# Sandwich of a scan mixer and local attention on one core: group 0 goes first through the mixer and both norms, the norms of the others lie between the tile steps

**Profile.** How to read it: one execution, slowest core, us unless ns; L and a number is a source line. 1 busy time by engine, 2 the same in 40 slices (tenths; PEclk the granted TensorE clock), 3 DMA queues, 4 the chain that set the end, 5 groups by cost and what they waited for, 6 DMA issues and landing times.

```text
span 429.6 us, 11061 instructions
## 1 busy us (share of the span) xinstructions
PE 356.0 (83%) x3856; PEld 293.5 (68%) x3856; DVE 321.4 (75%) x755; ACT 274.8 (64%) x836; POOL 298.5 (69%) x247
## 2 busy tenths in 40 slices
PE   1574174999999999999999999999999989988781
PEld 1353163767778787878787887888788868766661
DVE  6889964688769767976797688678879878955653
ACT  2542253688767786867786788678867867764320
POOL 2200409889999889888998699869877988780222
PEclk9967558899999999999999999999999999998966
DMA  7700033321242105211511341133204220220110
GB/s 248 241 0 0 13 106 80 82 57 33 63 111 64 32 21 152 55 31 47 141 42 33 80 119 38 29 113 85 61 4 118 63 56 2 57 57 2 24 49 25
DMA packets 42373, 28.29 MB, mean 66 GB/s; under 512 B 21668, under 2 KB 36566, under 8 KB 42326
## 3 DMA queue, kind: packets, MB, share of 16 engines
q1 hardware_dynamic: 42325, 27.68, 24.5%
HBM read 13.51 MB, written 3.15 MB: 39 GB/s over the span
## 4 chain that ended last, share of the span: by engine, by line
PE 41%; DVE 21%; POOL 20%; issue 10%; ACT 5%; DMA 1%; POOLq 0%; DVEq 0%; ACTq 0%
POOL rn L508 7%; PE bank L727 5%; PE upper L709 5%; POOL rot L553 4%; PE bank L780 4%; DVE rot_sin L1172 4%; DVE rot_cos L1172 3%; POOL rot L542 3%; ACT probs L912 3%; PE bank L651 2%; DVE normed L1060 2%; PE bank L769 2%; PE bank L591 2%; PE upper L660 2%; PE bank L772 2%
## 5 line engine op out<-in xcount | busy, mean ns | idle before, releaser
L912 ACT ACTIVATE probs<-upper,neg_max 128x128 f32<-128x128 f32 x256 | 90.4, 369 | 48.5 <-DVE neg_max L1220 48.4
L508 POOL TENSOR_TENSOR rn<-floored,minus_half 128x16 f32<-128x16 f32 x32 | 93.7, 2929 | 2.7
L542 POOL TENSOR_TENSOR rot<-rot_cos,rot_sin 128x512 f32<-128x512 f32 x32 | 40.8, 1276 | 44.4 <-issue 23.1
L1220 DVE TENSOR_REDUCE neg_max<-upper 128x4 f32<-128x512 f32 x64 | 43.2, 685 | 27.4 <-PE upper L709 27.4
L553 POOL TENSOR_TENSOR rot<-rot,rn 128x1024 f32<-128x1024 f32 x32 | 60.9, 1903 | 2.5
L912 ACT ACTIVATION_READ_ACCUMULATOR probs<-upper,neg_max 128x1 f32 x256 | 53.0, 207 | 0.0
L591 PE MATMUL bank<-wqkv_hi,act_t_hi 128*128 128x512 f32 x96 | 43.4, 452 | 7.9 <-DVE act_t_lo L1158 2.8
L1172 DVE TENSOR_TENSOR rot_cos<-bank,tab 128x512 f32<-128x512 f32 x64 | 43.6, 681 | 1.7 <-PE bank L595 1.6
L1172 DVE TENSOR_TENSOR rot_sin<-bank,tab 128x512 f32<-128x512 f32 x64 | 43.5, 680 | 0.0
L543 POOL TENSOR_TENSOR rot<-rot_cos,rot_sin 128x512 f32<-128x512 f32 x32 | 41.0, 1281 | 0.0
L1179 DVE TENSOR_REDUCE ss<-sq 128x16 f32<-128x1024 f32 x32 | 38.7, 1210 | 2.4 <-ACT sq L953 2.3
(11 more groups left out here) (142 smaller groups left out, 865.7 us busy)
## 6 DMA issues: line engine op xcount, KB each, us to landing
v_mid<-v_tok SPq DMA_DIRECT2D x64, 128.0 KB, 2.3
tab_raw<-tables SPq DMA_DIRECT2D x8, 512.0 KB, 3.5
h_tok<-group_in SPq DMA_DIRECT2D x14, 128.0 KB, 3.3
x_res<-group_in SPq DMA_DIRECT2D x28, 64.0 KB, 1.9
wqkv_raw<-wqkv SPq DMA_DIRECT2D x2, 768.0 KB, 7.0
x_in<-x SPq DMA_DIRECT2D x4, 256.0 KB, 3.7
head_scale<-head_scales SPq DMA_DIRECT2D x8, 128.0 KB, 4.0
group_in<-normed SPq DMA_DIRECT2D x4, 256.0 KB
```

Source lines behind the costliest of these rows:

```text
L508: pool.tensor_tensor(rn[:, 0:2 * HEADS], floored[:, 0:2 * HEADS], minus_half[:, :], ALU.pow).then_inc(rn_ready, 1)
L542: pool.tensor_tensor(rot[cur.par][:, :, 0:32], rot_cos[:, :, 0:32], rot_sin[:, :, 32:64], ALU.add).then_inc(rot_added, 1)
L912: last = act.activation(probs[:, h, :], s_bank[half][:, (h % 4) * P:(h % 4 + 1) * P], ACT.Exp, bias=neg_max[a.par][:, h:h + 1], accum_out= ...
L1220: dve.tensor_reduce(neg_max[a.par][:, 4 * half:4 * half + 4], src, AX.X, ALU.max, negate=True).then_inc(max_ready, 1)
```

**Old kernel.**

| | before |
|---|---|
| time, median of 3 | 431.43 us |
| time of the profiled execution | 431.43 us |
| its span | 429.6 us |
| TensorE busy | 356.0 us, 83% |
| VectorE busy | 321.4 us, 75% |
| ScalarE busy | 274.8 us, 64% |
| GpSimd busy | 298.5 us, 69% |
| mean granted clock of TensorE | 0.932 of full speed |
| the chain that ended last | TensorE 41%, VectorE 21%, GpSimd 20%, issue 10% |

**Task.**

```python
def _attn_ref(x, W_hg, W_out):
    hidden, gate = split(x @ W_hg.T)
    # h[t] = sigmoid(-gate[t]) * h[t-1] + sigmoid(gate[t]) * g(hidden[t])
    # g(v) = v + 0.5 for v >= 0, sigmoid(v) below: max(v, 0) + min(sigmoid(v), 0.5)
    return h @ W_out.T

def shift_token(t):              # the upper 64 columns come from the token before
    t1, t2 = jnp.split(t, 2, axis=-1)
    t2 = jnp.pad(t2, ((0, 0), (1, 0), (0, 0)))[:, :-1]
    return jnp.concatenate([t1, t2], axis=-1)

def _layer(x, ...):
    q, k, v = split(shift_token(x) @ wqkv)            # 8 heads of 64
    q, k = l2norm(q) * qs, l2norm(k) * ksc
    q, k = rotary_xpos(q, k)                          # cos/sin tables by token
    x = x + local_attention(q, k, v) @ wo             # windows of 64, look back one
    h = _layernorm(shift_token(x)) * lg + lb
    a, g = split(h @ w1 + b1)
    return x + (a * gelu(g)) @ w2 + b2

x = x + _layernorm(_attn_ref(_layernorm(x)))          # norm "x", mixer, norm "o"
x = x + _layernorm(two_layers(_layernorm(x)))         # norm "f", layers, last norm
```

**Modification.** Group 0's path is put first on every engine. Its roots, and those of some other groups, are GpSimd powers in place of VectorE Newton steps. ScalarE normalises groups 1 to 3. Group 0's input no longer goes through a shifting DMA: the transposes read it as it is, and the two evictions write the upper 64 features one column further. Of groups 1 to 3, the second norm, the addition and the third norm are placed between the first tile steps, and so are the mixer's last output products and the bias products. The low halves of layer 0's weights are made by GpSimd. The rotary tables are loaded and scaled two tiles at a time, and further ahead.

```diff
@@ SyncE @@
-            sp.dma_start(h_tok[1:113, :, 64:128], normed[0:112, 0:GT, 64:128]).then_inc(h_first_in, 16)
-            sp.dma_start(h_tok[113:128, :, 64:128], normed[112:127, 0:GT, 64:128]).then_inc(h_first_in, 16)
...
+            sp.wait_ge(xf_first, 1)
+            sp.dma_start(group_in[1, 0:1, :], normed[P - 1:P, GT - 1, :]).then_inc(xf_stored, 16)
+            sp.dma_start(x_res[:, :, :], normed[:, 0:GT, :]).then_inc(x_res_first, 16)
...
+                    if j == 0 and number and G == 0:
+                        store_mixed(1)
+                        sp.wait_ge(xf_stored, 16 * 3)
...
+                    if j == 3 and number and G == 0:
+                        store_mixed(2)
+                        store_mixed(3)
+                        sp.wait_ge(xf_stored, 16 * 6)
@@ GpSimd @@
+            def ln_roots(kind, g, n, variance_in, value, done):
...
+                pool.tensor_tensor(ln_floor[:, cols], ln_mean_var[:, cols, 1], eps[:, 0:n], ALU.add).then_inc(ln_floored, 1)
+                pool.wait_ge(ln_floored, rounds["floored"])
+                pool.tensor_tensor(ln_rn[:, cols], ln_floor[:, cols], minus_half[:, 0:n], ALU.pow).then_inc(done, 1)
...
+            def scale_tables(H, pair):
...
+                pool.tensor_tensor(tab[:, two, :], tab_raw[:, two, :], scale, ALU.mult).then_inc(tab_ready, 1)
...
+            low_halves(wqkv_lo[0], wqkv_raw[0], wqkv_hi[0], 1)
+            ln_roots("o", 0, GT, o_var, 1, o_dev)
+            scale_tables(0, 1)
+            cut_hidden(1)
+            ln_roots("f", 0, GT, f_var, 1, f_dev)
+            gate_values(1)
+            cut_hidden(2)
+            cut_hidden(3)
+            gate_values(2)
+            gate_values(3)
+            cols = ln_roots("o", 1, GT, o_var, 2, o_dev)
+            ln_shifts(cols, o_dev, 2, o_shift)
+            low_halves(w1_lo[0], w1_raw[0], w1_hi[0], 2)
...
-                    if not (number and not 0 <= G < LAST - 1):
-                        scale_table(G + 1, j)
...
+                    if j == 2 and not (number and G >= LAST - 1):
+                        scale_tables(G + 2, 0)
+                        if not (number and G >= LAST - 2):
+                            scale_tables(G + 2, 1)
@@ TensorE @@
-            for g in range(GROUPS - 1):
-                mixer_transpose(g + 1)
-                mixer_project(g + 1)
-                mixer_out(g)
-            mixer_out(GROUPS - 1)
...
+            mixer_transpose(1)
+            pe.wait_ge(w_out_in, 16)
+            mixer_out(0)
+            mixer_transpose(2)
+            mixer_project(1)
+            mixer_transpose(3)
+            mixer_project(2)
+            mixer_project(3)
...
-            shift_products()
-            pe.wait_ge(low_split, PIECES)
             transpose_inputs(0)
+            mixer_out(1)
...
+            pe.wait_ge(w_split, 1)
+            pe.wait_ge(sig_done, 3 * GROUPS)
+            pe.wait_ge(hidden_read, GROUPS)
...
+                    if number and G == 0 and j == 0:
+                        pe.wait_ge(mix_act, GROUPS - 1)
+                        pe.wait_ge(w_split, 2)
                     if cur.valid:
                         project_qkv(cur)
+                    if number and G == -1 and j == 1:
+                        mixer_out(2)
+                        mixer_out(3)
+                        pe.wait_ge(mix_act, 1)
+                    if number and G == -1 and j in (1, 2):
+                        shift_products(j - 1)
...
+                    if number and G == -1 and j == 2:
+                        pe.wait_ge(b1_ready, 1)
+                        pe.wait_ge(mix_act, 2)
                     if prev.valid:
                         scores(prev)
@@ ScalarE @@
+            def save_first_inputs():
+
+                act.wait_ge(ht_done, 1)
+                act.copy(act_t_hi[0:64, :], ht_bank[0:64, :])
+                act.copy(act_t_hi[64:128, 1:GTOK], ht_bank[64:128, 0:GTOK - 1])
+                act.copy(act_t_hi[64:128, 0:1], zeros[64:128, 0:1]).then_inc(ht_hi, 1)
...
+                    if number and G == -1 and j == 2:
+                        act.wait_ge(shift_ready, 1)
+                        normalise_mixed(2)
+                        normalise_inputs(1)
+                        normalise_mixed(3)
+                    if number and G == 0 and j == 2:
+                        act.wait_ge(shift_ready, 2)
+                        normalise_inputs(2)
+                        normalise_inputs(3)
@@ VectorE @@
+            dve.wait_ge(mixed, 1)
+            steps.mark(group_stats("o", 0, out_of(0)))
+            group_moments("o", 0).then_inc(o_var, 1)
+            mixer_split(2)
+            dve.wait_ge(o_dev, 1)
+            dve.wait_ge(o_var, 1)
+            link(group_normalise("o", 0, out_of(0)))
+            add_mixed(0)
+            steps.mark(group_stats("f", 0, tile_of(0)))
+            group_moments("f", 0).then_inc(f_var, 1)
+            mixer_split(3)
+            later_values(1)
+            dve.wait_ge(f_dev, 1)
+            dve.wait_ge(f_var, 1)
+            group_normalise("f", 0, tile_of(0)).then_inc(xf_first, 1)
+            later_scan(1)
...
+            split_first_inputs()
+            later_values(2)
+            later_values(3)
+            dve.wait_ge(mixed, 2)
+            steps.mark(group_stats("o", 1, out_of(1)))
+            group_moments("o", 1).then_inc(o_var, 1)
+            later_scan(2)
+            later_scan(3)
...
+                    if number and G == -1 and j == 1:
+                        dve.wait_ge(mixed, 3)
+                        steps.mark(group_stats("o", 2, out_of(2)))
+                        dve.wait_ge(mix_act, 1)
+                        add_mixed(1)
...
+                    if number and G == -1 and j == 1:
+                        steps.mark(group_stats("f", 1, tile_of(1)))
+                        dve.wait_ge(mixed, 4)
+                        steps.mark(group_stats("o", 3, out_of(3)))
+                    if number and G == -1 and j == 2:
+                        for kind, g in (("o", 2), ("o", 3), ("f", 1)):
+                            last = group_moments(kind, g)
+                        steps.mark(last)
+                        inverse_deviations(LN_AT["o", 2], 3 * GT)
+                        shift_biases()
+                    if number and G == -1 and j == 3:
+                        dve.wait_ge(mix_act, 2)
+                        add_mixed(2)
+                        steps.mark(group_stats("f", 2, tile_of(2)))
+                    if number and G == 0 and j == 0:
+                        dve.wait_ge(mix_act, 3)
+                        add_mixed(3)
+                        steps.mark(group_stats("f", 3, tile_of(3)))
+                    if number and G == 0 and j == 1:
+                        for g in (2, 3):
+                            last = group_moments("f", g)
+                        steps.mark(last)
+                        inverse_deviations(LN_AT["f", 2], 2 * GT)
```

More of the change, by code:

```diff
@@ L483, in low_half @@
                     pool.tensor_tensor(lo[:, cols], raw[:, cols], hi[:, cols].bitcast(F32), ALU.subtract).then_inc(w_split, 1)
[L485 to L500, removed]
+            def scale_tables(H, pair):
+                pool.wait_ge(tab_in, 32 * (H + 1))
+                two = slice(2 * pair, 2 * pair + 2)
+                scale = head_scale[:, pair:pair + 1, :].broadcast_to([P, 2, TABW])
+                pool.tensor_tensor(tab[:, two, :], tab_raw[:, two, :], scale, ALU.mult).then_inc(tab_ready, 1)
+            pool.wait_ge(init_done, 5)
+            ln_roots("x", 0, GT, x_var, 1, x_dev)
+            cols = ln_roots("x", 1, GT, x_var, 2, x_dev)
+            ln_shifts(cols, x_dev, 2, x_shift)
+            pool.wait_ge(w_mix_high, 1)
+            pool.tensor_tensor(w_hg_lo[:, :], w_hg_raw[:, :], w_hg_hi[:, :].bitcast(F32), ALU.subtract).then_inc(w_mix_split, 1)
+            cols = ln_roots("x", 2, 2 * GT, x_var, 3, x_dev)
+            ln_shifts(cols, x_dev, 3, x_shift)
+            low_halves(wqkv_lo[0], wqkv_raw[0], wqkv_hi[0], 1)
[11 more added lines that the diff above has]
+            low_halves(w1_lo[0], w1_raw[0], w1_hi[0], 2)
             def norm_roots(t):
@@ L625, in _ @@
             mixer_project(0)
-            for g in range(GROUPS - 1):
-                mixer_transpose(g + 1)
-                mixer_project(g + 1)
-                mixer_out(g)
-            mixer_out(GROUPS - 1)
-            pe.wait_ge(mix_done, 2)
-            pe.wait_ge(mix_act, GROUPS - 2)
+            mixer_transpose(1)
[6 more added lines that the diff above has]
+            mixer_project(3)
             def transpose_inputs(G):
-                if isinstance(G, int) and G == 0:
-                    pe.wait_ge(h_first_in, 16 * 5)
+                first = isinstance(G, int) and G == 0
+                if first:
+                    pe.wait_ge(xf_first, 1)
                 else:
@@ L641, in transpose_inputs @@
                 for k in range(GT):
```

(156 more changed lines are left out.)

275 lines of the change are left out of this document (122 added, 153 removed).

**Effect.** The edit saved 2.9% of the run time.

The changed kernel takes 419.37 us (median of four runs, 418.48 to 420.4), where the kernel before took 431.69 us beside it. The ratio is 0.9705 with a 95% interval of 0.968 to 0.973: 12.3 us less, and the forecast was 418.

A forecast was written before the change was run, and what follows sets the result against it. The prediction took a mostly VectorE chain to bound the kernel before the first projection, and TensorE after it. Its sum was 431.4 - 20 + 7, less a little for the tables: 418 us, range 410 to 425.

The forecast's parts named there:

- The start: First projection of queries, keys and values: predicted at 39 to 40 us, 20 earlier than 59.46.
- its path from there: Group 0 from mixer output to projection: normalisations, statistics, addition, roots, transposes and shifted evictions, some 12 us, reaching 36 to 37.
- the wait for the gates and hidden values of the other groups: Before the first projection, until the gates and hidden values of all four groups have left their banks: 3 us added.
- What comes back in the first steps: Between the first five tile steps: 14 us of VectorE work and 9.4 us of ScalarE normalisations, mostly hidden, charged 7 us.
- the wait of the first scores: First tile's scores wait for the bias addition and two normalised groups, the next tile for a third; within the 7 us.
- the tables: Steady part: table scaling leaves the spot before the roots, but TensorE bounds the stage, so at most 1 us.
- The way to the other side: Projection only 10 us earlier and VectorE's 14 us between the steps wholly on the chain: 435 us; slower had chance 0.04.

**Why the prediction was right in the end, and which steps of it missed.**

**The main cause.** The kernel is faster because the first projection of queries, keys and values starts at 40.26 us in place of 59.46, group 0 no longer waiting for the norms of the other three groups, for the mixer's last output products and for the bias products. With everything changed but the rotary tables, which were loaded and scaled as before, the kernel took 420.28 us against 431.33, and every tile from tile 7 to the last came 10.9 to 11.1 us earlier than in the kernel before. That an earlier start arrives at the end was shown by moving it once more: with one GpSimd subtraction held back until group 0's scan was done, the first projection began 3.2 us earlier, every tile 2.6 to 3.7 us earlier, and the kernel took 415.0 us in place of 419.4 (ratios to the kernel before of 0.9585 to 0.9667 and 0.968 to 0.973). How the 19.2 us divide among the parts of the new order (the place of the norms, the powers on GpSimd, the shift without a DMA, the bias products) no run took apart.

**The start: right as a sum, and in part by luck.** The prediction let group 0's mixer output be ready near 24.4 us, gave its path from there 12 us and the wait for the gates and hidden values of the other groups 3 us, which made 39 to 40 us. The trace has 40.26. The output was ready at 22.50, 1.9 us earlier than that. The path took some 14.5 us, about 2 more than its terms add up to: the second normalisation took 2.75 us, beside two GpSimd instructions, where about 1.3 was charged, and the addition 1.08 for 0.7, while the short root computations were slightly cheaper than charged (0.20 and 1.0 us, 1.2 together, for 1.5). The other groups cost 3.2 us, as charged: 1.5 us of ScalarE's sigmoids in front of the evictions of group 0's input, and 1.7 us from the end of its low halves at 38.53 us to the projection, with two hidden values on VectorE in between. So an output that came early hid a path that was too short by about as much. The output could have come earlier still: VectorE's cut of the sigmoid took 3.63 us beside a GpSimd subtraction, and not the 0.43 us it takes alone, and with the subtraction held back the projection began at 37.02.

**What comes back in the first steps: the reason right, the size too small.** The prediction charged 7 us for all that was put between the first steps (statistics, additions, Newton steps, two scans, 20 normalisations) and named the wait of the first scores. That wait is there, 4.3 us for ScalarE's normalised group. With the tables as before, 8.4 us were given back by tile 7: 2.8 ahead of the first tile's roots, where two scans and one group's statistics stand before the first rotation, 4.5 between tiles 1 and 2, where the first scores wait, and 1.1 behind. With the norms between the steps left out, the changed kernel took 414.69 us, 4.7 us less, so that the norms are 4.7 us of what is lost. What the scans and the new order cost of the rest was not measured by itself. In the kernel as changed the loss by tile 10 was 11.5 us.

**The step that failed: the tables.** The prediction said that the steady part hardly changes, that the scaling of tables is worth at most 1 us since TensorE bounds the stage. The total kept to that, but not for this reason: it is two effects, each some 3 to 5 us, that nearly cancel. In the first passes the new tables for a tile are scaled just before it needs them, and VectorE stands idle 4.05 us before tile 6's rotation, for a scaling on GpSimd; the lead drops from 12.2 to 7.9 us between tiles 5 and 7. In the steady part the lead grows again, from 7.7 us at tile 10 to 12.6 at tile 30, about 1 us in each pass of four steps. The new tables alone, put into the kernel before, showed both: 5.7 us behind at tile 10, 0.9 behind at tile 30, and a time of 431.54 us against 431.46. A TensorE that is busy 94.74 of 100 us still has 5 us of idle time, and some of it hung on GpSimd: at the one tile in four whose roots follow the norm's on GpSimd, the lead grew by 0.7 us, the size of the scaling of 0.73 to 0.76 us that was taken from between the two. When instead one scaling of 1.28 us was put ahead of the norm's roots, the lead fell by 0.5 to 0.6 us at the same tiles, and the kernel took 423.66 us.

**The sum.** 19.2 earlier, less 11.5 lost by tile 10, plus 4.8 regained by tile 30, less 0.7 at tile 31, make 11.8 us. Behind the last tile 0.8 more were lost, which gives the 11.0 us between the two profiled executions (431.43 and 420.4); the medians are 12.3 apart, and the sum is no finer than that. The prediction had 20 less 7, plus a little. Without the tables the kernel gained 11.1 us where this had 13, from a start 0.5 us short and a charge 1.4 us too small. With them it came to 418 because a loss of some 3.3 us by tile 10 and a gain of some 4 us behind it, both left out, nearly cancelled. Whether the tables are worth the 0.9 us between 420.28 and 419.37 us is not settled: the intervals of the two ratios, 0.9712 to 0.9805 and 0.968 to 0.973, overlap.

**The way to the other side** needed a start only 10 us earlier and all of VectorE's 14 us on the chain. The start was 19.2 us earlier. VectorE was indeed nearly full at first, busy 18.82 of 20 us from 40 to 60 us while TensorE was busy 12.46, but only 4.62 of 10 from 60 to 70 us, and the norms' part of the work cost the kernel 4.7 us at the end.

**What to carry to other kernels.**

When all items go through a prologue together and the pipeline behind it starts with the first of them, look for the first item's own path: here 19 us of start were to be had for 8 us of disturbance behind, and the 3.2 us by which the start was moved once more arrived at the end in full. Judge work moved off an engine's queue by what stands right behind it there, in the first passes and in the steady ones apart, for a change of order can lose in the one what it gains in the other and leave the total still. And two instructions placed side by side on VectorE and GpSimd are not free of each other: see which of them read SBUF.

**What the runs showed of the hardware.**

The unexpected part was how long VectorE instructions are held beside GpSimd. VectorE's and GpSimd's timelines of the changed kernel:

```profile
13.98 3.63 DVE L1179 TENSOR_SCALAR sig_hidden<-sig_hidden 128x512 f32<-128x512 f32 x1 [2.60 <-ACT sig_hidden L953]
17.64 0.69 DVE L1165 SCALAR_TENSOR_TENSOR value_b<-bank,sig_hidden 128x512 f32<-128x512 f32 x1
...
25.26 1.37 DVE L1153 TENSOR_SCALAR normed<-upper,ln_mean_var,ln_rn 128x128 f32<-128x128 f32 x4 [0.55 <-POOL ln_rn L495]
...
30.50 2.75 DVE L1153 TENSOR_SCALAR normed<-x_in,ln_mean_var,ln_rn 128x128 f32<-128x128 f32 x4 [0.27 <-POOL ln_rn L495]
```

```profile
13.90 3.42 POOL L511 TENSOR_TENSOR wqkv_lo<-wqkv_raw,wqkv_hi 128x1536 fp32r<-128x1536 f32 x1
...
25.19 1.31 POOL L538 TENSOR_TENSOR tab<-tab_raw,head_scale 128x512 f32<-128x512 f32 x1
...
30.43 1.27 POOL L524 TENSOR_TENSOR value_b<-value_b,sig_gate 128x512 f32<-128x512 f32 x1
```

VectorE's cut of the sigmoid, an instruction of 0.43 us, began 0.08 us after GpSimd's subtraction and ended only after it, at 17.61 us. With the first pair of tables one step earlier, the same cut began at 13.76 and took 0.43 us, and the product of two SBUF tiles behind it took 3.23 us; a form with two SBUF inputs in the cut's place took 3.79. In the run with the tables one step earlier the instruction between the two, which has one input in PSUM, took 0.69 us beside the subtraction. Its timeline has the product:

```profile
14.95 3.23 DVE L1183 TENSOR_TENSOR value_b<-value_b,sig_gate 128x512 f32<-128x512 f32 x1
```

The two normalisations tell the same: out of PSUM 1.37 us beside a GpSimd instruction, out of SBUF 2.75, where the first norm's four took 1.11 in the kernel before.

It can also go the other way. Group 0's addition on VectorE, of two SBUF tiles, began 0.07 us after a GpSimd instruction in the changed kernel:

```profile
26.66 1.08 DVE L1210 TENSOR_TENSOR x_in<-x_in,normed 128x512 f32<-128x512 f32 x1
```

```profile
26.59 1.50 POOL L517 TENSOR_SCALAR sig_hidden<-sig_hidden 128x512 f32<-128x512 f32 x1
```

With the tables as before it began 0.03 us ahead of that instruction:

```profile
26.70 0.69 DVE L1208 TENSOR_TENSOR x_in<-x_in,normed 128x512 f32<-128x512 f32 x1
```

```profile
26.73 2.02 POOL L516 TENSOR_SCALAR sig_hidden<-sig_hidden 128x512 f32<-128x512 f32 x1
```

Behind GpSimd the addition took 0.39 us longer and GpSimd's instruction 1.50 us; ahead of it the addition took its 0.69 and GpSimd's instruction 0.52 us longer. In the first case the addition ended before GpSimd's instruction did, so not every VectorE instruction is held to the end of the one beside it. No run was made to separate these cases.

The Trainium skill, in its page "GPSIMD Engine Reference", section 1, "Specifications", says that GpSimd shares its SBUF interfaces with VectorE, with contention for VectorE instructions "in a 2-port perf mode or with two SBUF inputs". The trace agrees: 3.79 and 3.23 us for two SBUF inputs, 3.63 us for the one-input form that runs at 0.43 us alone where the two-input ones take 0.69 (the trace does not name its mode), and 0.69 us for those with an input in PSUM.
